# Phase one of a graph network kernel: two sums over product tiles part ways, and outputs, gates and messages move

## The chip, the cores and the metric

The kernel runs on one core of one Trainium2 chip. A core has five engines, each with its own queue of instructions worked off in order: TensorE (matmuls and transposes; PE in the profile, with its weight loads as PEld), VectorE (DVE), ScalarE (ACT), GpSimd (POOL, which here only issues gathers and scatters) and SyncE (SP, which only issues plain transfers). Engines wait for each other by semaphores. The metric is the time of one execution on the device, in microseconds (us); lower is better.

## The reference

There are 100,000 nodes with 32 features and 25,000 edges, sorted by their destination. Two layers follow each other, each on the normalized and rectified rows of the nodes. The first layer, where the change lies, computes for each edge a message from the rows of its two ends:

```python
h = 2.0 ** 0.5 * relu(emb @ W1 / 10.0 ** 0.5)
w = (h @ W2 / 16.0 ** 0.5).reshape(E, 7, MUL, MOUT)
s_out = PW_S * (xs . wa_s + INV_SQRT3 * (xv . y1) . wb_s)
g_out = PW_S * (xs . wa_g + INV_SQRT3 * (xv . y1) . wb_g)
v_out = PW_V * (three products of xs, xv, y1, y2 with wc, wd, we)
s_act = TANH_GAIN * tanh(s_out)
gates = TANH_GAIN * tanh(g_out)
edge_ftr = concat([s_act, gates[:, :, None] * v_out]) * norm[:, None]
return segment_sum(edge_ftr, edge_dst)
```

(The dots stand for the sums over 16 channels that the reference writes as einsums.) The second layer is an attention over the same edges. The result has the shape of the node rows.

## The kernel before, in words

**Layout.** Each of the 128 partitions holds T = 196 edges in a row. Phase one, the first layer, takes them in NG = 28 groups of GA = 7 tiles; a tile is one edge of each partition. The functions `group` of the four engines' blocks are unrolled in two parities (b = 0 and 1) and run once per group g. Nothing but these lists and the semaphores orders the work.

**What a group does.** GpSimd gathers the rows of both ends of each edge into `x_rows` (L688), 14 gathers a group, several groups ahead; `paced` holds a gather back until TensorE has made enough products. VectorE sums and centres the rows of group g + 2 (`row_sums` L1398, `centre` L1401, `variance` L1407), and normalizes those of group g + 1 (`normalize`, L1411 to L1426). ScalarE makes from them the first f16 parts (`first_parts`, L805) and VectorE the second (`second_part`, L1430). TensorE turns the units so made, in three chunks (`turn_units`, L1074); ScalarE copies each chunk to SBUF (`turned`, L810). `hidden` (L800) puts h of the group on SBUF.

For each tile t of group g TensorE makes a `product` of three matmuls (L1086, L1089, L1090) into one of two PSUM buffers, so that product t waits until tile t - 2 has been read. The tile is then multiplied by h into `prod` (the area `h1d_or_products`): by ScalarE in 16 activations for t = 2 and 5 (`multiply`, L822), by VectorE in one instruction for the others (`multiply`, L1444). `prod` is there once only; a tile of the next group overwrites that of this one.

The 16 channels of `prod` are summed on TensorE by matmuls with the identity, in `sum_tiles` (L1095). For tiles 0, 1 and 2 VectorE first adds the two halves of the channels (`halve`, L1437, into `first_half`, the area `halves_or_steps`); `sum_first` then sums these 8 channels (16 instructions of 144 columns in the profile, two to a matmul of the code), and `sum_rest` the 16 channels of tiles 3 to 6 (32 instructions of 192 columns). Both write the PSUM tile `sums`, whose view is `outs`. `outputs` on VectorE (L1515 to L1519) forms the vector part `vmix` from it, `gates` on ScalarE (L834) takes the tanh, and `messages` on VectorE (L1525 to L1534) multiplies them and runs the segmented scan. `keep_run` on ScalarE (L838) stores the running sums, and `flags` (L829) spreads the flags for the next scan.

**Order.** Before the change, TensorE runs both sums of group g - 1 behind product 2 of group g. `sum_first` waits there for the halved tiles and, since `sums` is overwritten, for gates and outputs of the group before. VectorE's list for a group is: multiply 0 and 1, normalize, row sums, the dense steps, centre, second_part, outputs(g - 1), multiply 3, halve, multiply 4, messages(g - 1), variance, multiply 6. ScalarE's is: the embedding, first_parts, multiply 2, squares, gates(g - 1), hidden, the first chunk of turned units, multiply 5, the second chunk, the roots (`deviation` L777 and `dense_deviation` L786, with a table load ahead of them), keep_run(g - 1), flags, the third chunk. A second table load stands ahead of the tanh.

**Dense slices.** Beside the edges, the rows of all nodes are normalized in slices, to be stored as the base of the output. `SLICE1` gives the groups that take a slice on: 16 of the 28 (0, 1, 3, 4, 6, 7, 9, 10, 12, 13, 15, 18, 19, 21, 23, 26). In such a group VectorE sums and centres the slice (`dense_sums` L1454, `dense_centre` L1457), ScalarE squares it (`dense_square`, L782), VectorE sums the squares (`dense_variance`, L1463) and ScalarE takes the root; in the group after, VectorE scales and adds it (L1469, L1474). SyncE loads and stores the slices, and at four marks stores the running sums (`store_runs`).

Behind phase one, a search for the edges' source sums (from L1594) and phase two, the attention (`group2`), follow; the change does not touch them.

The lines in which the sums wait:

```python
            def sum_first(g):
                pe.wait_ge(s_half, g + 1)
                if past(g, 0):
                    pe.wait_ge(s_tanh, g)
                    pe.wait_ge(s_vmix, g)
                sum_tiles(first_half, HID // 2, 0, FIRST).then_inc(s_sumA, 1)
```

Of the kernel before, what the change touches and what calls it, by code (L numbers as in the profile page):

```python
# [16 lines left out]
HID = 16  # L17
# [13 lines left out]
def build_gnn(nc, x, src, dst, attr10, attr3, weight, W1, W2, Wq, Wk, Wv, Wout, out):  # L31
    N = x.shape[0]
    E = src.shape[0]
    GA = 7
# [72 lines left out]
    with ctx:  # L107
# [409 lines left out]
        def past(g, n):  # L517

            return g > n

        def fits(g):

            return g < NG

        def spread(ap, axis, dims):
            full = [slice(None)] * (len(ap.shape) + 1)
            full[axis] = None
            return ap[tuple(full)].to_broadcast(dims)
# [203 lines left out]
        def _(act):  # L732
# [70 lines left out]
            def first_parts(n):  # L803
                act.wait_ge(s_h, n + 1)
                nc.scalar.copy(slots[:, :, 0:2, :], spread(hflat, 2, [P, UNITS * GA, 2, VU])).then_inc(s_hi, 1)  # L805
# [7 lines left out]
            def multiply(g, b, t):  # L813
                act.wait_ge(s_tens, g * GA + (t + 1))
                if past(g, 0):
                    if t < FIRST:
                        act.wait_ge(s_half, g)
                    else:
                        act.wait_ge(s_sumB, g)
                bank = tens[(b + t) % 2][:, :].rearrange("p (a c) -> p a c", a=2)  # L820
                for j in range(HID):
                    last = nc.scalar.activation(prod[:, 2 * t:2 * t + 2, j, :], bank[:, :, j * OG:(j + 1) * OG],  # L822
                                                ACT.Copy, scale=hid[:, b, t, j:j + 1])
                last.then_inc(s_tact, 1)
# [7 lines left out]
            def gates(g):  # L832
                act.wait_ge(s_vmix, g + 1)
                nc.scalar.activation(gate[:, 0], outs[:, :, 0:VU], ACT.Tanh).then_inc(s_tanh, 1)  # L834

            def keep_run(g, b):
                act.wait_ge(s_run, g + 1)
                nc.scalar.copy(cols(run, g), runT[:, b, :, 1:].rearrange("p f t -> p t f")).then_inc(s_runc, 1)  # L838
# [17 lines left out]
            def group(k, b):  # L856

                g = k * 2 + b
                next1, next2 = fits(g + 1), fits(g + 2)
                if next1:  # L860
                    take_emb(g + 1)
                    first_parts(g + 1)
                if next2:
                    stage_emb(g + 2)
                multiply(g, b, BY_ACT[0])
                if next2:
                    square(g + 2)
                if g in SLICE1:
                    dense_square(SLICE1[g])
                if past(g, 0):  # L870
                    gates(g - 1)
                if next1:
                    hidden(g + 1, 1 - b)
                    turned(g + 1, 1 - b, range(1))
                multiply(g, b, BY_ACT[1])
                if next1:
                    turned(g + 1, 1 - b, range(1, 2))
                if next2:
                    deviation(g + 2)
                if g in SLICE1:  # L880
                    dense_deviation(SLICE1[g])
                if past(g, 0):
                    keep_run(g - 1, 1 - b)
                flags(g, b)
                if next1:
                    turned(g + 1, 1 - b, range(2, NCH))
# [9 lines left out]
                group(k, 1)  # L896
            group(NP - 1, 0)
            group(NP - 1, 1)
            gates(NG - 1)
            keep_run(NG - 1, 1)  # L900

# [117 lines left out]
        def _(pe):  # L1019
# [73 lines left out]
            def sum_tiles(terms, n, a, b):  # L1093
                for j in range(n):
                    mm = nc.tensor.matmul(sums[:, a * OUTS:b * OUTS].rearrange("p (c o) -> p c o", o=OG), ident[:],  # L1095
                                          terms[:, :, j, :], start=(j == 0), stop=(j == n - 1))
                return mm

            def sum_first(g):
                pe.wait_ge(s_half, g + 1)  # L1100
                if past(g, 0):
                    pe.wait_ge(s_tanh, g)
                    pe.wait_ge(s_vmix, g)
                sum_tiles(first_half, HID // 2, 0, FIRST).then_inc(s_sumA, 1)

            def sum_rest(g):
                pe.wait_ge(s_tfree, (g + 1) * NDV)
                pe.wait_ge(s_tact, (g + 1) * NACT)
                sum_tiles(prod[:, 2 * FIRST:], HID, FIRST, GA).then_inc(s_sumB, 1)

            def group(k, b):
                g = k * 2 + b
                more = fits(g + 1)
                product(g, b, 0)
                product(g, b, 1)
                if more:
                    turn_emb(g + 1)
                product(g, b, 2)
                if past(g, 0):
                    sum_first(g - 1)  # L1120
                    sum_rest(g - 1)
                product(g, b, 3)
                if more:
                    hidden_product(g + 1)
                    turn_units(g + 1, 1 - b, range(1))
                product(g, b, 4)
                if more:
                    turn_units(g + 1, 1 - b, range(1, 2))
                product(g, b, 5)
                if more:  # L1130
                    turn_units(g + 1, 1 - b, range(2, NCH))
                product(g, b, 6)

            turn_emb(0)
            hidden_product(0)
# [5 lines left out]
                group(k, 1)  # L1141
            group(NP - 1, 0)
            group(NP - 1, 1)
            sum_first(NG - 1)
            sum_rest(NG - 1)

            def search(c, pairs):
                pe.wait_ge(s_S, c + 1)
# [108 lines left out]
        def _(dve):  # L1257
# [182 lines left out]
            def multiply(g, b, t):  # L1440
                dve.wait_ge(s_tens, g * GA + (t + 1))
                if t == 0:
                    dve.wait_ge(s_hid, g + 1)
                v.tensor_tensor(  # L1444
                    prod[:, 2 * t:2 * t + 2],
                    tens[(b + t) % 2][:, :].rearrange("p (a c) -> p a c", a=2)[:, :, 0:HID * OG].rearrange(
                        "p a (j o) -> p a j o", o=OG),
                    hid[:, b, t, :][:, None, :, None].to_broadcast([P, 2, HID, OG]), ALU.mult).then_inc(s_tfree, 1)


            def dense_sums(d, dsum=dstat[0:DP, 0, :]):
                pieces = 1 if d == ND - 1 else 0
                dve.wait_ge(s_xl[d % 2], (d // 2 + 1 + pieces) * 16)
                v.tensor_reduce(dsum, xin[0:DP, d % 2], AX, ALU.add)  # L1454
# [57 lines left out]
            def outputs(g, b):  # L1512

                dve.wait_ge(s_sumB, g + 1)
                v.tensor_tensor(vmix[:], spread(outs[:, :, VU:OG], 3, [P, GA, MOUT, 3]),  # L1515
                                spread(cols(unit, g), 2, [P, GA, MOUT, 3]), ALU.mult)
                v.tensor_copy(msgT[:, :, 0:1], runT[:, 1 - b, :, GA:])
                v.drain()
                v.tensor_tensor(vmix[:], vmix[:], outs[:, :, OG:].rearrange("p t (k w) -> p t w k", k=3), ALU.add  # L1519
                                ).then_inc(s_vmix, 1)  # L1520
# [20 lines left out]
            def group(k, b):  # L1541

                g = k * 2 + b
                next1, next2 = fits(g + 1), fits(g + 2)
                multiply(g, b, 0)
                multiply(g, b, 1)
                if next1:
                    normalize(g + 1)
                if next2:
                    row_sums(k + 1, b)  # L1550
                if g - 1 in SLICE1:
                    dense_scale(SLICE1[g - 1])
                    dense_add(SLICE1[g - 1])
                else:
                    v.drain()
                if next2:
                    centre(g + 2)
                if g in SLICE1:
                    dense_sums(SLICE1[g])
                if next1:  # L1560
                    second_part(g + 1)
                if g in SLICE1:
                    v.drain()
                    dense_centre(SLICE1[g])
                if past(g, 0):
                    outputs(g - 1, 1 - b)
                multiply(g, b, 3)
                halve(g)
                multiply(g, b, 4)
                if past(g, 0):  # L1570
                    messages(g - 1, 1 - b)
                if next2:
                    variance(g + 2)
                if g in SLICE1:
                    dense_variance(SLICE1[g])
                multiply(g, b, 6)

            group(0, 0)
            group(0, 1)
# [2 lines left out]
                group(k, 1)  # L1582
            group(NP - 1, 0)
            group(NP - 1, 1)
            outputs(NG - 1, 1)
            messages(NG - 1, 1)

# [315 lines left out]
```

## Time and profile before

| | us |
|---|---|
| median of 3 runs | 1173.68 (1172.63 to 1173.85) |
| the profiled execution | 1173.05 |
| its span, first to last instruction | 1171.2 |
| TensorE busy | 784.3 (67%) |
| VectorE busy | 936.1 (80%) |
| ScalarE busy | 834.7 (71%) |
| GpSimd busy | 800.7 (68%) |
| granted TensorE clock, mean | 0.79 of full speed |

The busy times are sums over the whole span; no engine is busy throughout, and the stages have different limits, so the shares don't say what bounds a stage. The profile's further views do: the chain of waits follows the work that ended last back from instruction to instruction; the waits say which engine stood idle for whom; the timeline lists an engine's instructions with start and length, runs of the same instruction merged (x16), and the idle time before them in brackets. A start-to-start distance is often shorter than an instruction's length, since an engine's instructions overlap at their ends. The granted clock of TensorE is either 0.50 (1.2 GHz) or 1.00 (2.4 GHz) of full speed; a stretch in which it changes shows a value between.

### The profile page before, as it was taken

What the parts mean: (1) busy time and instruction counts of PE and PEld (TensorE: products, weight loads), DVE (VectorE), ACT (ScalarE), POOL (GpSimd) and SP (SyncE); (2) the same over time, 40 slices, a digit from 0 to 9 for tenths busy, and PEclk for the clock granted to TensorE, in tenths of its full rate; (3) what the DMA queues carried; (4) which work ended last, traced back from release to release, by engine and by line L of the source; (5) the groups of instructions that cost most, each with busy time, mean ns of one, the idle gap of its engine ahead of it and who ended that gap; (6) DMA issues with size and microseconds to landing.
All of it is one profiled execution on the core that took longest, in us unless ns stands there. A gap on an engine that the chain in (4) does not pass through costs nothing.

```text
span 1171.2 us, 15651 instructions
## 1 busy us (share of the span) xinstructions
PE 784.3 (67%) x4467; PEld 588.5 (50%) x4467; DVE 936.1 (80%) x1754; ACT 834.7 (71%) x2399; POOL 800.7 (68%) x796
## 2 busy tenths in 40 slices
PE   1267878787878787878863423344777777777753
PEld 0145757575757665666742212222455565655542
DVE  6578888888887778787648778887799999999982
ACT  0448787888878887888755467776687787887860
POOL 6777777777777767772006777777777777766653
PEclk9866778787878787878775555555899999999986
DMA  5122121213121113111025344453000000000000
GB/s 118 42 48 57 35 62 28 63 28 92 37 65 26 33 27 92 27 31 37 8 96 203 94 125 119 118 134 89 15 13 11 12 11 12 11 11 9 10 8 7
DMA packets 41914, 60.37 MB, mean 52 GB/s; under 512 B 18705, under 2 KB 32325, under 8 KB 41572
## 3 DMA queue, kind: packets, MB, share of 16 engines
q1 hardware_dynamic: 13464, 46.79, 12.9%
q0 software_dynamic: 25184, 12.32, 6.6%
q8 instruction: 37, 0.61, 0.2%
q10 hardware_dynamic: 3180, 0.26, 0.2%
q14 instruction: 49, 0.40, 0.1%
HBM read 40.33 MB, written 19.37 MB: 51 GB/s over the span
## 4 chain that ended last, share of the span: by engine, by line
PE 27%; DVE 26%; ACT 15%; DVEq 14%; DMA 7%; issue 6%; POOL 5%; SPq 0%; POOLq 0%
PE sums L1095 20%; ACT features_or_rows L978 7%; POOL x_rows L688 5%; DVEq L1794 5%; DMA out_dram<-xin 3%; DMA xin<-in_x 3%; DVE halves_or_steps L1437 3%; ACT L967 3%; DVE run L1783 3%; DVE tens L1755 2%; DVE h1d_or_products L1444 2%; DVEq L1526 2%; ACT run L969 2%; DVE dstat L1463 2%; PE tens L1086 2%
## 5 line engine op out<-in xcount | busy, mean ns | idle before, releaser
L715 POOL DMA_INDIRECT out_dram<-agg_or_stacks,scatter_index x196 | 192.8, 983 | 84.1 <-issue 59.3
L688 POOL DMA_INDIRECT x_rows<-in_x,src_index x196 | 198.6, 1013 | 75.3 <-issue 48.8
L708 POOL DMA_INDIRECT agg_or_stacks<-run_sums,sum_row_index x196 | 202.0, 1030 | 64.5 <-issue 59.1
L688 POOL DMA_INDIRECT x_rows<-in_x,dst_index x196 | 202.6, 1034 | 59.7 <-issue 58.5
L822 ACT ACTIVATE h1d_or_products<-tens,hid 128x48 f32<-128x48 f32 x896 | 176.8, 345 | 9.4 <-PE tens L1090 9.3
L1095 PE MATMUL sums<-h1d_or_products,ident 128*128 128x192 f32 x896 | 154.6, 332 | 0.0
L1095 PEld LDWEIGHTS sums<-h1d_or_products,ident 128*128 128x128 f32 x896 | 151.4, 197 | 0.0
L1444 DVE TENSOR_TENSOR h1d_or_products<-tens,hid 128x768 f32<-128x768 f32 x140 | 130.6, 950 | 6.8 <-PE tens L1090 6.6
L978 ACT ACTIVATE features_or_rows<-stack_turned,is_last 128x132 f32<-128x132 f32 x196 | 85.9, 519 | 54.1 <-DVE stack_turned L1765 54.1
L1158 PE MATMUL sums<-one_column,halves_or_steps 128*128 128x1 f16 x112 | 22.1, 197 | 130.9 <-DVE halves_or_steps L1594 96.1
L1095 PE MATMUL sums<-halves_or_steps,ident 128*128 128x144 f32 x448 | 109.3, 432 | 0.0
L1095 PEld LDWEIGHTS sums<-halves_or_steps,ident 128*128 128x128 f32 x448 | 101.3, 315 | 3.3
L1158 PEld LDWEIGHTS sums<-one_column,halves_or_steps 128*128 128x128 f16 x112 | 14.2, 127 | 152.1 <-DVE halves_or_steps L1594 95.9
L1227 PE MATMUL turnB<-features_or_rows,ident 128*128 128x132 f32 x448 | 60.9, 292 | 39.5 <-ACT features_or_rows L978 39.5
L1227 PEld LDWEIGHTS turnB<-features_or_rows,ident 128*128 128x128 f32 x448 | 55.4, 199 | 47.8 <-ACT features_or_rows L978 47.8
L805 ACT CAST agg_or_stacks<-agg_or_stacks 128x1120 f16<-128x1120 f32 x28 | 31.5, 1125 | 60.2 <-DVE agg_or_stacks L1426 60.2
L1086 PE MATMUL tens<-w_of_scalars,agg_or_stacks 96*128 96x384 f16 x98 | 38.5, 393 | 46.0 <-DVE h1d_or_products L1444 31.0
L1086 PE MATMUL tens<-w_of_scalars,stack_turned 96*128 96x384 f16 x98 | 39.4, 402 | 43.8 <-DVE h1d_or_products L1444 27.9
L911 ACT ACTIVATE below<-sums,bias_of_src 128x196 bf16<-128x196 f32 x112 | 46.4, 419 | 24.7 <-PE sums L1160 24.6
L1765 DVE TENSOR_TENSOR_SCAN stack_turned<-run,tens 128x1024 f32<-128x1024 f32 x28 | 63.2, 2259 | 0.0
L1515 DVE TENSOR_TENSOR vmix<-sums,features_or_rows 128x168 f32<-128x168 f32 x28 | 9.3, 332 | 67.1 <-PE sums L1095 67.1
L1772 DVE TENSOR_TENSOR dsqr<-stack_turned,small 128x896 f32<-128x896 f32 x28 | 49.1, 1754 | 0.1
(331 smaller groups left out, 2261.4 us busy)
## 6 DMA issues: line engine op xcount, KB each, us to landing
src_everywhere<-src_by_columns SPq DMA_DIRECT2D x14, 896.0 KB
xin<-in_x SPq DMA_DIRECT2D x27, 449.5 KB
out_dram<-xin SPq DMA_DIRECT2D x27, 449.5 KB
x_rows<-in_x,src_index POOLq DMA_INDIRECT x196, 2.7
x_rows<-in_x,dst_index POOLq DMA_INDIRECT x196, 2.8
run<-run_sums SPq DMA_DIRECT2D x1, 3136.0 KB, 10.3
agg_or_stacks<-run_sums,sum_row_index POOLq DMA_INDIRECT x196, 3.3
out_dram<-agg_or_stacks,scatter_index POOLq DMA_INDIRECT x196, 2.1
```

The source lines that it names most:

```text
L688: nc.gpsimd.indirect_dma_start(xs[:, t, side, :], None, x, bass.IndirectOffsetOnAxis(ap=idx[:, t:t + 1], axis=0)).then_inc(s_gath[g % LEAD ...
L708: nc.gpsimd.indirect_dma_start(aggr[:, t, :], None, rs, bass.IndirectOffsetOnAxis(ap=ridx[:, t:t + 1], axis=0)).then_inc(s_rsg[t // GA], 16)
L715: nc.gpsimd.indirect_dma_start(out, bass.IndirectOffsetOnAxis(ap=sidx[:, t:t + 1], axis=0), aggr[:, t, :], None, bounds_check=N - 1, oob_i ...
L822: last = nc.scalar.activation(prod[:, 2 * t:2 * t + 2, j, :], bank[:, :, j * OG:(j + 1) * OG], ACT.Copy, scale=hid[:, b, t, j:j + 1])
L978: last = nc.scalar.activation(head_rows[:, t, :], numer[:, b, :, 1 + t], ACT.Copy, scale=last_of_first[:, g * GA + t:g * GA + t + 1])
L1086: nc.tensor.matmul(bank[:, 0:HID * OG], stackT[b][:, TURNS * t, :], w_s[:].rearrange("c j o -> c (j o)"), start=True, stop=True)
L1095: mm = nc.tensor.matmul(sums[:, a * OUTS:b * OUTS].rearrange("p (c o) -> p c o", o=OG), ident[:], terms[:, :, j, :], start=(j == 0), stop= ...
L1227: nc.tensor.matmul(head_sum, ident[:], head_rows[:, t, :], start=(t == 0), stop=(t == GA))
L1444: v.tensor_tensor(prod[:, 2 * t:2 * t + 2], tens[(b + t) % 2][:, :].rearrange("p (a c) -> p a c", a=2)[:, :, 0:HID * OG].rearrange("p a (j ...
L1765: v.tensor_tensor_scan(numer[:, b, 0:HF].rearrange("p n t -> p (n t)"), decay[:, b, 0:HF].rearrange("p n t -> p (n t)"), terms.rearrange(" ...
L1772: v.tensor_tensor(heads_out, numer[:, b, 0:HF, 1:].rearrange("p (h f) t -> p h t f", h=HEADS), spread(den_rec, 3, [P, HEADS, GA, FEAT]), A ...
L1794: v.drain()
```

## The change

On TensorE the two sums part: `sum_rest(g - 1)` stays behind product 2 and now comes first, with the waits for gates and outputs of the group before; `sum_first(g - 1)` goes behind product 5. Products 4, 5 and 6 move ahead of one chunk of turns each. On VectorE `outputs(g - 1)` moves to the end of the group, behind multiply 6 and `halve`; multiply 3 waits for `sum_rest` itself and moves ahead of `second_part` and `dense_centre`; `messages` are those of group g - 2. On ScalarE `gates(g - 2)` come first in the group and `keep_run(g - 2)` takes the place of `keep_run(g - 1)`; `first_parts` moves behind multiply 2. Behind the last group the two groups still open are finished.

```diff
@@ scalar: group @@
+                if past(g, 1):
+                    gates(g - 2)
                 if next1:
                     take_emb(g + 1)
-                    first_parts(g + 1)
                 if next2:
                     stage_emb(g + 2)
                 multiply(g, b, BY_ACT[0])
+                if next1:
+                    first_parts(g + 1)
                 if next2:
                     square(g + 2)
                 if g in SLICE1:
                     dense_square(SLICE1[g])
-                if past(g, 0):
-                    gates(g - 1)
...
-                if past(g, 0):
-                    keep_run(g - 1, 1 - b)
+                if past(g, 1):
+                    keep_run(g - 2, b)
                 flags(g, b)
...
+            gates(NG - 2)
+            keep_run(NG - 2, 0)
             gates(NG - 1)
             keep_run(NG - 1, 1)
@@ tensor @@
             def sum_rest(g):
                 pe.wait_ge(s_tfree, (g + 1) * NDV)
                 pe.wait_ge(s_tact, (g + 1) * NACT)
+                if past(g, 0):
+                    pe.wait_ge(s_tanh, g)
+                    pe.wait_ge(s_vmix, g)
                 sum_tiles(prod[:, 2 * FIRST:], HID, FIRST, GA).then_inc(s_sumB, 1)
+
+            def sum_first(g):
+                pe.wait_ge(s_half, g + 1)
+                sum_tiles(first_half, HID // 2, 0, FIRST).then_inc(s_sumA, 1)
...
                 product(g, b, 2)
                 if past(g, 0):
-                    sum_first(g - 1)
                     sum_rest(g - 1)
                 product(g, b, 3)
+                product(g, b, 4)
                 if more:
                     hidden_product(g + 1)
                     turn_units(g + 1, 1 - b, range(1))
-                product(g, b, 4)
+                product(g, b, 5)
+                if past(g, 0):
+                    sum_first(g - 1)
                 if more:
                     turn_units(g + 1, 1 - b, range(1, 2))
-                product(g, b, 5)
+                product(g, b, 6)
                 if more:
                     turn_units(g + 1, 1 - b, range(2, NCH))
-                product(g, b, 6)
...
+            sum_rest(NG - 1)
             sum_first(NG - 1)
-            sum_rest(NG - 1)
@@ vector @@
             def outputs(g, b):
 
                 dve.wait_ge(s_sumB, g + 1)
+                dve.wait_ge(s_sumA, g + 1)
...
                 if g in SLICE1:
                     dense_sums(SLICE1[g])
+                if past(g, 0):
+                    dve.wait_ge(s_sumB, g)
+                multiply(g, b, 3)
                 if next1:
                     second_part(g + 1)
                 if g in SLICE1:
                     v.drain()
                     dense_centre(SLICE1[g])
-                if past(g, 0):
-                    outputs(g - 1, 1 - b)
-                multiply(g, b, 3)
-                halve(g)
                 multiply(g, b, 4)
-                if past(g, 0):
-                    messages(g - 1, 1 - b)
+                if past(g, 1):
+                    messages(g - 2, b)
                 if next2:
                     variance(g + 2)
                 if g in SLICE1:
                     dense_variance(SLICE1[g])
                 multiply(g, b, 6)
+                halve(g)
+                if past(g, 0):
+                    outputs(g - 1, 1 - b)
+                else:
+                    v.drain()
...
+            messages(NG - 2, 0)
+            v.drain()
             outputs(NG - 1, 1)
             messages(NG - 1, 1)
```

## Rows read from the trace of the kernel before

**Rows 1.** Chain of waits in order of time, phase one: start us, us, what.

```profile
90.05 1.36 DVE halves_or_steps L1437
...
291.29 8.68 PE sums L1095 x48
...
308.43 0.48 PE tens L1086
...
310.44 9.33 PE sums L1095 x48
...
588.52 1.36 DVE halves_or_steps L1437
```

**Rows 2.** Timeline of VectorE, groups 12 and 13: start us, us, instruction, [idle before].

```profile
301.98 1.36 DVE L1437 TENSOR_TENSOR halves_or_steps<-h1d_or_products 128x1152 f32<-128x1152 f32 x1 [0.16 <-issue]
...
305.80 0.60 DVE L1407 TENSOR_REDUCE stat<-agg_or_stacks 128x14 f32<-128x448 f32 x1
...
317.36 0.73 DVE L1430 TENSOR_TENSOR agg_or_stacks<-agg_or_stacks 128x560 f16<-128x560 f32 x1
318.18 1.12 DVE L1457 SCALAR_TENSOR_TENSOR dcen<-xin,dstat 124x928 f32<-124x928 f32 x1
319.80 0.33 DVE L1515 TENSOR_TENSOR vmix<-sums,features_or_rows 128x168 f32<-128x168 f32 x1 [0.50 <-PE sums L1095]
...
320.56 0.95 DVE L1444 TENSOR_TENSOR h1d_or_products<-tens,hid 128x768 f32<-128x768 f32 x1
321.67 1.39 DVE L1437 TENSOR_TENSOR halves_or_steps<-h1d_or_products 128x1152 f32<-128x1152 f32 x1 [0.16 <-issue]
```

**Rows 3.** Waits over the whole span: who waited <- for whom: us, times, longest.

```profile
DVE vmix L1515 <- PE sums L1095: 67.1, 26, 7.2
...
POOL x_rows L688 <- PE tens L1090: 23.8, 39, 3.1
```

**Rows 4.** Timeline of ScalarE, groups 12 and 13.

```profile
302.61 3.17 ACT L822 ACTIVATE h1d_or_products<-tens,hid 128x48 f32<-128x48 f32 x16 [0.33 <-PE tens L1090]
...
306.53 1.28 ACT L777 ACT_TABLE_LOAD   x1
...
308.04 0.30 ACT L786 ACTIVATE dstat<-dstat,eps 124x29 f32<-124x29 f32 x1
...
309.01 0.89 ACT L810 COPY stack_turned<-turnB 96x896 f16<-96x896 f16 x1
...
319.33 0.98 ACT L782 ACTIVATE dsqr<-dcen 124x928 f32<-124x928 f32 x1 [1.37 <-DVE dcen L1457]
...
321.62 0.26 ACT L834 ACTIVATE gate<-sums 128x112 f32<-128x112 f32 x1
321.78 0.35 ACT L800 ACTIVATE hid<-small,gain_of_hidden 128x112 f32<-128x112 f32 x1
322.02 0.90 ACT L810 COPY agg_or_stacks<-turnA 96x896 f16<-96x896 f16 x1
```

**Rows 5.** Timeline of TensorE, group 13.

```profile
314.37 5.39 PE L1095 MATMUL sums<-h1d_or_products,ident 128*128 128x192 f32 x32
319.60 0.33 PE L1086 MATMUL tens<-w_of_scalars,stack_turned 96*128 96x384 f16 x1
...
319.97 0.23 PE L1090 MATMUL tens<-w_of_vectors,stack_turned 48*128 48x128 f16 x1
...
320.44 0.56 PE L1074 MATMUL turnA<-identh,agg_or_stacks 128*96 128x128 f16 x7
```

**Rows 6.** Timeline of TensorE, the first wide matmuls of one sum.

```profile
562.34 1.17 PE L1095 MATMUL sums<-h1d_or_products,ident 128*128 128x192 f32 x3
```

**Rows 7.** TensorE in stretches: us, PE busy (x), granted clock, DMA share, GB/s.

```profile
307.50:308.00 0.50, 0.00 (x0) 0.59 0.05 6
...
314.00:314.50 0.50, 0.50 (x4) 0.59 0.00 0
```

**Rows 8.** Timeline of VectorE, the step behind phase one.

```profile
603.61 1.13 DVE L1594 TENSOR_SCALAR halves_or_steps<-src_everywhere,first_dst 128x1792 f16<-128x1792 f32 x1
```

## What the change will do: the prediction

> **What bounds the kernel now.** The change touches phase one alone, 28 groups of seven tiles. The chain of waits was read first. From the first sum over the tiles on, every group shows the same loop: the 48 identity matmuls of the two sums run unbroken on TensorE for 8.68 or 9.33 us, then VectorE reads the outputs, multiplies tile 3, halves, multiplies tile 4, forms the messages and multiplies tile 6, and only then can TensorE make the products that stand ahead of the next sums [rows 1]. Group 12's halving starts at 301.98, group 13's at 321.67: a period of 19.69 [rows 2]. From group 1's halving at 90.05 to group 27's at 588.52 there are 26 periods in 498.5 us, 19.17 each [rows 1]. The waits say what VectorE loses in it: 67.1 us ahead of the outputs, for the sums [rows 3]. They also show a second limit close by: GpSimd, which gathers the rows, waited for TensorE only 39 times for 23.8 us, and a gap of 0.3 lies between any two of its gathers, so 23.8 - 39 x 0.3 = 12.1 us is all that a faster loop could win before the gathers pace it.
>
> **The new loop.** The edit takes the outputs away from the end of the sums, which is meant to free VectorE. But it also closes a loop through ScalarE. I follow it from the moment T at which multiply 3 of a group starts, using durations of groups 12 and 13. Two kinds of group differ: 16 with a dense slice that is summed and centred in the group ("dense" below), 12 without.
>
> Dense group: multiply 3 takes 0.95; second_part and its drain 0.82 (317.36 to 318.18); dense_centre 1.12 [rows 2]. That is T + 2.9. dense_square stands on ScalarE ahead of hidden and of the first copy of turned units, and waits for it: 0.98, then hidden 0.24 (321.78 to 322.02), the copy 0.90 [rows 4]: T + 5.0. Multiply 5 comes behind these in ScalarE's order. From its start to the end of the third copy of turned units ScalarE has one unbroken list, with the square-root table and both roots, the kept run and the flags in it: 302.61 to 309.01 + 0.89 = 7.29 [rows 4]: T + 12.3. Only now come the tanh table (1.28, as the load in the rows) and the gates (0.26), T + 13.85, since gates(g - 1) is the first thing of ScalarE's next group. They are not late on account of their input: outputs(g - 1) end at about T + 10. sum_rest(g) now carries the wait for those gates, so it starts there; behind it in TensorE's queue stands product 3, and behind that product 3's multiply, which is the next T. Product 3 and two handovers cost 0.65 (319.60 to 319.97 + 0.23, and 0.05) [rows 5]. So a dense period is 14.5 + the length of sum_rest.
>
> Group without a slice: multiply 3 0.95, second_part 0.73, the turn of seven units 0.56 [rows 5] (the copy waits for it, not for a dense step), the copy 0.90, then 7.29 less 0.2 for the dense root, then 1.28, 0.26, 0.65 and about 0.05 for a handover: 12.45 + sum_rest.
>
> Other chains were walked against it. VectorE's from T: what it did from the halving at 301.98 to the sums at 310.44 is 8.5 [rows 1, 2]; with the outputs (0.76), multiply 3, second_part and dense_centre moved in front that is 12.1 to the end of product 2, less than 13.85. sum_first between product 5 and product 6 delays multiply 6 by 1 to 2 us in groups without a slice, which ends under their 11.8 too. The gathers need less than now, since the loop slows. First_parts moves behind multiply 2 and still ends ahead of its reader. SP's store of kept runs waits one group longer for its run; its next store and load are needed a group later, and nothing waits for them: zero.
>
> **The length of sum_rest.** Its 32 wide matmuls took from 314.37 to 319.60, 5.23 us, at full clock, 0.163 each [rows 5]; at half the clock I count twice that, 0.32, which fits the 1.17 of three of them there (two starts and a last one of about 0.53) [rows 6]. Bounds: 5.2 if all are fast, 10.3 if all are slow. Now the 16 narrow ones go first and take the slow part: the granted clock fell from 1.00 to 0.50 at about 307.6, after a stretch in which TensorE mostly waited, and rose at about 314.4, 6.0 us after the unbroken run had begun with product 1 at 308.43 [rows 1, 7]. The other stretch of 48 is 0.65 shorter, so it was slow for 1.3 less, 4.7. After the edit TensorE has little but products 0, 1 and 2 (about 2 us of work) between T + 6 and T + 13.85, so I take it to be at 1.2 GHz when sum_rest starts; the run begins with sum_rest itself. With 5.4 us slow (the middle of 4.7 and 6.0), half of that is lost: 5.2 + 2.7 = 7.9. sum_first then runs with the clock still up: 16 x 0.75 (144 columns against 192) x 0.163 = 1.95, beside VectorE's work.
>
> The 48 matmuls take 8.68 or 9.33 [rows 1] where 5.2 + 1.95 = 7.15 would do at full clock: 1.5 to 2.2 lost in a group, 41 to 59 us in 27 of them, before the edit already. The Trainium skill (TensorE: Matmul & The Clock Gate, "Part 1: The HAM clock gate") says that for modelling the ramp penalty is under 1% of a typical kernel's span; by that rule all slow sums after the edit would cost under 11.7 us (an estimate from the page), where I count 27 x 2.7 = 73. What the rows lose today speaks against it here.
>
> **Sum.** Dense: 14.5 + 7.9 = 22.4. Without: 12.45 + 7.9 = 20.35. Between group 1 and group 27 lie 15 and 11 of them: 336.0 + 223.9 = 559.9, against 498.5: +61.4. Start: in group 1 second_part, dense_centre and the outputs no longer stand ahead of multiply 3: -2.6 (0.73 + 1.12 + 0.76). Tail: now multiply 3 of group 27 starts 1.11 ahead of the halving at 588.52 and the search step at 603.61 [rows 8] ends the phase, 16.2 us. After: multiply 3 0.95, halving, multiply 4 and messages 3.82 (301.98 to 305.80 [rows 2]), multiply 6 0.95, outputs 0.76, and 0.8 of handovers and drains: 7.3; gates 0.3; sum_rest(27) 7.9; sum_first(27) 2.0; then outputs 0.76, gates 0.26, messages 1.5 (3.82 less a halving and a multiply) and 0.7 of handovers and drains: 20.7, +4.5. All behind that, search and phase two, only shifts. 61.4 - 2.6 + 4.5 = +63. The profiled execution took 1173.05 (span 1171.2); it becomes 1236. The median of the runs, 1173.68, is 0.6 higher, less than the working can tell.
>
> **Rivals.** (1) Faster: the clock stays up through the gap ahead of sum_rest. Then sum_rest takes 5.2, the periods are 19.7 and 17.65, 489.7 in all: -8.8 - 2.6 + 1.8 = -9.6, 1163. It decides where a sum loses under 9.6 / 27 = 0.36 us to the slow clock. For it: TensorE's work is spread more evenly. Against: the clock fell in each stretch of mostly waiting that I looked at [rows 7], and the new one is longer. (2) No change: the clock is down but rises early, and each sum loses 0.43: 1163.5 + 27 x 0.43 = 1175. For it: a product or two ahead of the sum may start the rise. Against: both stretches of 48 lost more, with two products ahead of them [rows 1]. The skill's rule above gives this time too. (3) Faster: the loop through ScalarE does not close as I walked it, and VectorE runs free of the sums. Then the gathers pace the phase: -12.1, 1161. For it: the 67.1 us are real. Against: every link of the loop is a wait or an order in the code, and together they have no slack. (4) Slower still: sum_first falls into the slow clock too (1.95 more, of which 1.2 shows in each of 11 groups, and 2 in the tail) and the slow part of sum_rest lasts 7 us instead of 5.4 (0.8 x 27): 1236 + 15 + 22 = 1273.
>
> **Numbers.** The forecast's branch 0.78, rival 1 0.07, rival 2 0.04, rival 3 0.04, rival 4 0.07. Faster by over 0.2% (about what a measurement of this kernel can tell from no change): 0.11; within: 0.04; slower: 0.85. In the forecast's branch the slow part may be 3 us (27 x 1.2 less: 1204) or 7 (1258); with the unknown handovers I give 1200 to 1262, the same with the other cases, as these hold 0.2 together.
>
> **What would show it.** Right: the waits ahead of sum_rest name the gates; VectorE waits for TensorE ahead of multiply 3, more in groups without a slice; ScalarE waits for dense_centre ahead of dense_square; multiply 3 follows itself by 22 and 20 us; the first matmuls of sum_rest are at half clock, sum_first is not; the waits for gathered rows vanish. Wrong: sum_rest starting right behind product 2, 32 matmuls in 5.3 us, or a period under 19.2.

## The result, and the profile after

The changed kernel takes 1229.69 us (median; 1229.28 to 1232.05), the kernel before in the same comparison 1172.67: a ratio of 1.049, with a 95% interval of 1.0479 to 1.0501. It was forecast slower, at 1236, with 1200 to 1262 as the range. The profiled execution took 1228.38 us (span 1226.6), 55.3 more than that of before; the forecast for it was +63.

All of the loss lies in phase one. It now ends, with the start of the search step, at 660.86 us where it ended at 603.61 [rows 8]: +57.3. What follows takes 1.9 less than before. VectorE's timeline of the changed kernel, the first instruction of the search step:

```profile
660.86 1.13 DVE L1605 TENSOR_SCALAR halves_or_steps<-src_everywhere,first_dst 128x1792 f16<-128x1792 f32 x1
```

The waits of the changed kernel, over the whole span (who waited <- for whom: us in total, times, longest):

```profile
DVE h1d_or_products L1448 <- PE tens L1093: 134.3, 43, 6.1
...
ACT dsqr L782 <- DVE dcen L1461: 97.6, 19, 6.6
...
POOL x_rows L688 <- PE tens L1093: 85.4, 60, 4.7
...
PE sums L1098 <- ACT gate L834: 42.3, 26, 3.8
```

The wait that the change set out to remove, VectorE's 67.1 us for the sums ahead of the outputs [rows 3], is gone from this list (one of 7.7 us is left, behind the last group). In its place VectorE waits 134.3 us for products ahead of a multiply, 111 of it ahead of multiply 3 (on average 3.9 in a group with a slice, 4.4 in one without). TensorE waits 26 times for the gates ahead of sum_rest, which it did not before. ScalarE waits for dense_centre, 86.9 of the 97.6 us within phase one. GpSimd, which before hardly waited, now waits 85.4 us for products: the gathers no longer press.

The chain of waits of the changed kernel through group 12, a group with a slice (start us, us, what), shows one turn of the loop from multiply 3 to multiply 3:

```profile
322.06 0.96 DVE h1d_or_products L1448
323.01 0.65 DVEq L1571
...
323.75 1.12 DVE dcen L1461
...
325.80 0.34 ACT hid L800
326.13 0.79 ACT stack_turned L810
326.92 3.02 ACT h1d_or_products L822 x16
329.94 0.79 ACT stack_turned L810
...
330.74 1.28 ACT L777
...
333.32 0.80 ACT stack_turned L810
...
334.14 1.28 ACT L834
...
335.43 0.27 ACT gate L834
335.70 0.25 issue
335.95 7.09 PE sums L1098 x32
343.04 0.16 PE tens L1089
...
343.58 0.96 DVE h1d_or_products L1448
```

Read it as a list of links, each released by the one above; dots stand for links left out. Multiply 3 starts at 322.06 and again at 343.58. Between them: second_part, dense_centre, then ScalarE alone from about 325 to 335.7 (square, hidden, first chunk, multiply 5, second chunk, square-root table, roots, kept run, flags, third chunk, tanh table, gate), then sum_rest and product 3. The square of dense_centre is not a link of this chain, which names an instruction of VectorE's queue (DVEq) there; ScalarE's timeline shows it, and its wait, at that place:

```profile
324.91 0.98 ACT L782 ACTIVATE dsqr<-dcen 124x928 f32<-124x928 f32 x1 [6.49 <-DVE dcen L1461]
```

The outputs, which the gates read, were done 3.3 us ahead of the gate, at 331.79 + 0.33 = 332.12 in VectorE's timeline: the gate is late because of its place in ScalarE's list.

```profile
331.79 0.33 DVE L1524 TENSOR_TENSOR vmix<-vmix,sums 128x168 f32<-128x168 f32 x1
```

TensorE's timeline of the changed kernel, in the groups around it, shows where the time stands in its queue:

```profile
311.36 0.32 PE L1089 MATMUL tens<-w_of_scalars,agg_or_stacks 96*128 96x384 f16 x1 [2.23 <-DVE h1d_or_products L1448]
...
313.42 8.10 PE L1098 MATMUL sums<-h1d_or_products,ident 128*128 128x192 f32 x32 [1.47 <-ACT gate L834]
...
324.67 2.23 PE L1098 MATMUL sums<-halves_or_steps,ident 128*128 128x144 f32 x16
...
333.76 0.28 PE L1093 MATMUL tens<-w_of_vectors,stack_turned 48*128 48x128 f16 x1
335.95 7.09 PE L1098 MATMUL sums<-h1d_or_products,ident 128*128 128x192 f32 x32 [1.90 <-ACT gate L834]
```

The 32 wide matmuls, 5.39 long in [rows 5], take 8.10 and 7.09; the 16 narrow ones take 2.23. The stretches of TensorE around the first of these sums (us, PE busy (x), granted clock, DMA share, GB/s) say why:

```profile
312.00:313.00 1.00, 0.00 (x0) 0.50 1.05 432
313.50:314.00 0.50, 0.50 (x2) 0.50 1.23 484
...
318.00:318.50 0.50, 0.50 (x3) 0.50 0.00 0
318.50:319.00 0.50, 0.50 (x4) 0.67 0.24 33
320.00:321.00 1.00, 1.00 (x8) 1.00 0.03 4
324.00:326.00 2.00, 2.00 (x19) 1.00 0.07 9
```

The clock is at half speed, 1.2 GHz, while TensorE waits for the gates, and rises some 5.4 us into the sum (313.42 to about 318.8); in the second sum quoted it rises 3.4 us after the start. The narrow sum runs at full speed. Before, it was the narrow one that met the slow clock [rows 7].

The page's groups of the sums in the changed kernel, all 28 groups together:

```profile
L1098 PE MATMUL sums<-h1d_or_products,ident 128*128 128x192 f32 x896 | 212.0, 412 | 42.3 <-ACT gate L834 42.3
...
L1098 PE MATMUL sums<-halves_or_steps,ident 128*128 128x144 f32 x448 | 73.9, 327 | 0.0
```

A wide sum is busy 212.0 / 28 = 7.6 us on average. The slow clock has moved for the most part from the narrow matmuls to the wide ones, which stand in the loop; 7 of the 28 narrow sums still take 3.84 to 3.90 us, the others 2.12 to 2.23.

### The profile page after: what moved, and what is told of

The parts are those of the page before. It is cut to its first block, busy times and chain, and to the rows that moved or that the text cites. A ratio compares the mean times of both kernels' runs of the same rounds, so it can differ in the third digit from the quotient of the medians.

```text
span 1226.6 us, 15706 instructions
## 1 busy us (share of the span) xinstructions
PE 792.9 (65%) x4467; PEld 608.5 (50%) x4467; DVE 931.4 (76%) x1754; ACT 830.3 (68%) x2397; POOL 789.1 (64%) x796
## 4 chain that ended last, share of the span: by engine, by line
ACT 32%; PE 22%; DVE 19%; DVEq 11%; DMA 6%; issue 5%; POOL 3%; SPq 0%; POOLq 0%
PE sums L1098 18%; ACT features_or_rows L981 7%; ACT h1d_or_products L822 6%; DVEq L1805 5%; POOL x_rows L688 3%; DMA xin<-in_x 3%; DMA out_dram<-xin 3%; ACT L970 3%; ACT L834 3%; ACT L777 3%; DVE run L1794 2%; DVE h1d_or_products L1448 2%; DVE tens L1766 2%; ACT stack_turned L810 2%; ACT agg_or_stacks L810 2%
## 5 line engine op out<-in xcount | busy, mean ns | idle before, releaser
L708 POOL DMA_INDIRECT agg_or_stacks<-run_sums,sum_row_index x196 | 199.4, 1017 | 64.8 <-issue 59.1
L1098 PE MATMUL sums<-h1d_or_products,ident 128*128 128x192 f32 x896 | 212.0, 412 | 42.3 <-ACT gate L834 42.3
L688 POOL DMA_INDIRECT x_rows<-in_x,dst_index x196 | 195.0, 995 | 59.7 <-issue 59.1
L1448 DVE TENSOR_TENSOR h1d_or_products<-tens,hid 128x768 f32<-128x768 f32 x140 | 130.7, 951 | 134.3 <-PE tens L1093 134.3
L1098 PEld LDWEIGHTS sums<-h1d_or_products,ident 128*128 128x128 f32 x896 | 204.5, 253 | 46.0 <-issue 42.6
L782 ACT ACTIVATE dsqr<-dcen 124x928 f32<-124x928 f32 x28 | 27.3, 976 | 97.6 <-DVE dcen L1461 97.6
L1231 PEld LDWEIGHTS turnB<-features_or_rows,ident 128*128 128x128 f32 x448 | 55.4, 199 | 48.1 <-ACT features_or_rows L981 48.1
L1098 PE MATMUL sums<-halves_or_steps,ident 128*128 128x144 f32 x448 | 73.9, 327 | 0.0
L1098 PEld LDWEIGHTS sums<-halves_or_steps,ident 128*128 128x128 f32 x448 | 67.5, 220 | 1.8
L1089 PE MATMUL tens<-w_of_scalars,agg_or_stacks 96*128 96x384 f16 x98 | 34.5, 352 | 43.6 <-DVE h1d_or_products L1448 27.8
L1089 PE MATMUL tens<-w_of_scalars,stack_turned 96*128 96x384 f16 x98 | 33.9, 346 | 39.1 <-DVE h1d_or_products L1448 25.8
```

The lines of the kernel that those rows point to most:

```text
L688: nc.gpsimd.indirect_dma_start(xs[:, t, side, :], None, x, bass.IndirectOffsetOnAxis(ap=idx[:, t:t + 1], axis=0)).then_inc(s_gath[g % LEAD ...
L708: nc.gpsimd.indirect_dma_start(aggr[:, t, :], None, rs, bass.IndirectOffsetOnAxis(ap=ridx[:, t:t + 1], axis=0)).then_inc(s_rsg[t // GA], 16)
L1089: nc.tensor.matmul(bank[:, 0:HID * OG], stackT[b][:, TURNS * t, :], w_s[:].rearrange("c j o -> c (j o)"), start=True, stop=True)
L1231: nc.tensor.matmul(head_sum, ident[:], head_rows[:, t, :], start=(t == 0), stop=(t == GA))
L1448: v.tensor_tensor(prod[:, 2 * t:2 * t + 2], tens[(b + t) % 2][:, :].rearrange("p (a c) -> p a c", a=2)[:, :, 0:HID * OG].rearrange("p a (j ...
```

## The experiments

Two questions were open: whether the loop through ScalarE is what sets the period, and whether the slow clock is what makes sum_rest long. Theory A is that of the prediction. Line numbers of the six kernels are their own. Each kernel was timed beside the kernel before, which took 1172.10 us beside the first four and 1170.78 beside the last two, where it took 1172.67 beside the changed kernel; so differences from the changed kernel hold to some 2 us.

**The gates alone.** On ScalarE the gates of group g - 1 move from the first place of the next group to the place behind the second chunk.

```diff
-                if past(g, 1):
-                    gates(g - 2)
                 if next1:
                     take_emb(g + 1)
...
                     turned(g + 1, 1 - b, range(1, 2))
+                if past(g, 0):
+                    gates(g - 1)
                 if next2:
                     deviation(g + 2)
```

> The changed kernel, with the gates of group g - 1 moved up on ScalarE from the first place of the next group to the place behind the second chunk of turned units, ahead of the roots; nothing else differs. Theory A (the gates are the last wait ahead of sum_rest, and the loop has no slack): the 42.3 us that TensorE waits for the gates ahead of the sums in the changed kernel go, product 2 ends last in their place, and the time falls by 30 to 42 us, to 1187 to 1200. Theory B (VectorE's list, with outputs and halving behind multiply 6, sets the period, and the gates only happen to come at the same time): the wait changes its name, the time stays within 6 us of 1230.

Measured: 1182.86 us, 1.0071 (1.0045 to 1.0097) times the kernel before: 46.8 less than the changed kernel. That is a little more than theory A's 30 to 42, and far from theory B's 6. The 42.3 us were thus true waiting and not a coincidence. sum_rest now starts straight behind product 2, as theory A said, in all groups but the last, whose sum stands behind the loop. The waits of this kernel in phase one:

```profile
DVE h1d_or_products L1447 <- PE tens L1092: 74.4, 43, 5.7
ACT dsqr L782 <- DVE dcen L1460: 53.8, 15, 5.7
...
ACT gate L834 <- DVE vmix L1523: 22.8, 18, 9.1
```

VectorE's wait for products falls from 132.8 us in phase one to 74.4 (55 of it ahead of multiply 3), and ScalarE's for dense_centre from 86.9 to 53.8. The period from multiply 3 to multiply 3 falls by 1.8 us in the groups with a slice and in those without alike. ScalarE now waits for the outputs (22.8 us, 18 times) where TensorE waited for the gates.

**The two steps alone.** second_part and dense_centre go back ahead of multiply 3.

```diff
-                if past(g, 0):
-                    dve.wait_ge(s_sumB, g)
-                multiply(g, b, 3)
                 if next1:
                     second_part(g + 1)
                 if g in SLICE1:
                     v.drain()
                     dense_centre(SLICE1[g])
+                if past(g, 0):
+                    dve.wait_ge(s_sumB, g)
+                multiply(g, b, 3)
                 multiply(g, b, 4)
```

> The changed kernel, with second_part and dense_centre back ahead of multiply 3 on VectorE, in the time in which it now waits for product 3. Theory A (dense_square, hidden, the first copy of turned units and multiply 5 on ScalarE all hang on these two steps, and through them the gates): ScalarE's 86.9 us of waiting for dense_centre shrink to under 30, the first copy comes 2.4 us earlier after multiply 3 in the 15 groups with a slice and 0.7 in the 11 others, and the time falls by 30 to 44 us, to 1186 to 1200. Theory B: VectorE's list is as long as before and comes in the same place of the loop, so at most the 1.9 us of the two steps in front of multiply 4 go, where VectorE waited anyhow: 1200 to 1230, with the wait of TensorE for the gates unchanged at about 42 us.

Measured: 1182.21 us, 1.0076 (1.005 to 1.0103) times before: 47.5 less than the changed kernel, again slightly more than theory A had. Its waits in phase one:

```profile
DVE h1d_or_products L1448 <- PE tens L1093: 69.0, 34, 7.6
...
PE sums L1098 <- ACT gate L834: 37.2, 26, 3.8
ACT dsqr L782 <- DVE dcen L1461: 23.6, 15, 2.2
```

This is the more telling of the two. TensorE still waits 37.2 us for the gates; that wait is not what shrank. The loop that ends in it became shorter, because the square on ScalarE no longer hangs on a step behind multiply 3 (23.6 us of waiting instead of 86.9 in phase one). The groups show it: with a slice the period falls from 21.9 us to 19.2 on average, without one, where second_part alone has moved, from 20.5 to 19.6. A wait's size alone does not tell what the loop would give back.

**Both.** The two edits above in one kernel.

> Both of the two edits before in one kernel. Theory A: what is last is then VectorE's chain from multiply 3 to product 2 and the sum behind it: 0.95 + 0.87 + 1.7 + 0.5 + 1.0 + 1.0 + 1.5 + 0.75 + 0.95 + 1.0 to the end of product 2, 7.4 for sum_rest, 0.65 to the next multiply 3, some 18.3 us in a group, or the 18.6 at which gathers can be made: 26 periods of 18.6 are 484 where the kernel before took 498, so 1160 to 1172, under the kernel before. Theory B: no better than the better of the two alone.

Measured: 1166.72 us, 0.9935 (0.9911 to 0.9959) times before: 63 us under the changed kernel, and 5 under the kernel before (0.65%), a small gain. The two gains of 47 do not add, since each edit shortens the same loop until something else is last. What that is, the waits of phase one say:

```profile
POOL x_rows L688 <- issue: 92.9, 305, 0.3
...
DVE stat L1401 <- DMA x_rows<-in_x,dst_index: 22.4, 12, 4.0
...
POOL x_rows L688 <- PE tens L1092: 7.6, 25, 0.3
```

GpSimd's gathers again stand 0.3 apart and wait for nothing else: none of its 25 waits for TensorE is longer than 0.3. All 392 gathers take from 5.71 to 536.00 us, 18.9 us for the 14 of a group, and the period from multiply 3 to multiply 3 is 18.8 on average. VectorE waits 22.4 us for gathered rows in phase one, where it waited 8.9 us in the kernel before. Phase one ends at 599.42. That the gathers are the bound is read from these rows, not shown by an experiment: a kernel with fewer or cheaper gathers was not tried. The chain of waits through phase one has 15.4% of its time in gathers and 25.0% in the sums, which still end last in many groups; the wide ones still take 7.0 us there, so the slow clock costs this kernel too, and these two edits together with filler were not tried.

**Filler for the clock.** The changed kernel with small matmuls that nothing reads, to keep TensorE busy while it waits.

```diff
+            def keep_busy(g, b, n):
+                pe.wait_ge(s_turned, g * NCH + 2)
+                for _ in range(n):
+                    nc.tensor.matmul(turn[(b + 1) % 2][:, 0:P], ident[:], ident[:], start=True, stop=True)
...
+                keep_busy(g, b, 14)
                 product(g, b, 2)
                 if past(g, 0):
+                    keep_busy(g, b, 14)
                     sum_rest(g - 1)
```

> The changed kernel, with 14 small matmuls that nothing reads (identity by identity, 128 columns) ahead of product 2 and 14 ahead of sum_rest, where TensorE now waits. Theory A: sum_rest takes 7.1 to 8.3 us only because the clock is at half speed when it starts; if the filler holds the clock up it takes 5.3, and the time falls by up to 26 x 2.1 = 55 us, to about 1175; if the clock falls all the same, the sums start up to 1.5 us later in groups where the filler runs slow, and the time stays or grows by up to 30 us, with the sums at 6 to 8 us. Rival C (the ramp costs under 1% of the span, by the row of the skill): a change of under 12 us with the clock at 1.00 throughout.

Measured: 1257.71 us, 1.0711 (1.0686 to 1.0737) times before. The time alone would fit theory A's second branch (up to 30 us more), but not for its reason: there the sums were to stay at 6 to 8 us. No theory had what happened: the sums became fast and the kernel slower, because the filler was twice as long as meant. TensorE's timeline of this kernel:

```profile
321.29 3.29 PE L1117 MATMUL turnB<-ident 128*128 128x128 f32 x28
...
324.94 3.39 PE L1117 MATMUL turnB<-ident 128*128 128x128 f32 x28
328.17 5.37 PE L1098 MATMUL sums<-h1d_or_products,ident 128*128 128x192 f32 x32
```

Each matmul of f32 in the code is two instructions on the chip, so 14 are 28 and last 3.3 us, in a wait of 1.5 to 2. The filler itself ended last. The sum behind it took 5.37, and so did all others but that of the last group, which has no filler ahead of it. So the first half of the theory holds (busy ahead, fast sum); the time decides nothing.

**Three short fillers.** Six such matmuls at three places; the third, behind the last chunk of turns, writes a free part of the sums' bank and lets the outputs wait for it (there sum_first itself signals nothing any more; the filler's last matmul does).

```diff
+                pe.wait_ge(s_turned, g * NCH + 2)
+                keep_busy(free)
                 product(g, b, 2)
                 if past(g, 0):
+                    keep_busy(free)
                     sum_rest(g - 1)
...
                     turn_units(g + 1, 1 - b, range(2, NCH))
+                if past(g, 0):
+                    keep_busy(sums[:, 3 * P:4 * P]).then_inc(s_sumA, 1)
```

> The changed kernel with six small matmuls that nothing reads at each of three places where TensorE waits: behind the last chunk of turns, ahead of product 2 and ahead of sum_rest. Each is some 1.4 us at full clock by the run before (0.116 an instruction, two to a matmul), less than the 1.5 to 1.9 us of wait at its place. Theory A: the clock stays up, sum_rest takes 5.2 in place of 6.9 to 8.4, and the time falls by 26 x 2.2 = 57 us, to 1168 to 1180. Rival C (the slow clock costs little, and the waits set the time): under 12 us from 1230. If the clock still falls in a part of the groups: in between, with sums of two lengths.

Measured: 1182.87 us, 1.0108 (1.0085 to 1.0131) times before, 46.8 under the changed kernel: four fifths of the 57, and far from rival C's 12. More work on TensorE, whose results nothing reads, made the kernel 3.8% faster than the changed one. TensorE's timeline of this kernel:

```profile
317.06 5.44 PE L1098 MATMUL sums<-h1d_or_products,ident 128*128 128x192 f32 x32 [0.68 <-ACT gate L834]
...
325.66 3.90 PE L1098 MATMUL sums<-halves_or_steps,ident 128*128 128x144 f32 x16
...
337.42 5.37 PE L1098 MATMUL sums<-h1d_or_products,ident 128*128 128x192 f32 x32
```

All 28 wide sums took 5.37 to 5.44. What is missing to 57: sum_rest at 337.42 started straight behind the filler, without a wait for the gates, so there the gates were not last any more; so it was in 18 of the 27 sums ahead of the last. Narrow sums in the slow clock (3.90 here) are no part of it: there are 7 of them, as many as in the changed kernel.

**One part undone: the split.** sum_first goes back in front of sum_rest.

```diff
                 if past(g, 0):
+                    sum_first(g - 1)
                     sum_rest(g - 1)
                 product(g, b, 3)
...
                 product(g, b, 5)
-                if past(g, 0):
-                    sum_first(g - 1)
```

> The changed kernel with one part undone: sum_first goes back in front of sum_rest behind product 2, with the wait for gates and outputs; outputs, gates, messages and all else stay where the change put them. Theory A: the split itself was a gain in the loop, since 16 of the 48 matmuls left it; with them back the sums take 9.2 in place of 7.5 and end that much later in every group, 26 x 1.7 = 44 us more, while multiply 6 no longer waits behind sum_first, which was not last: 1262 to 1282. Theory D (moving sum_first behind product 5 is itself a cause of the loss): the time falls under 1225.

Measured: 1269.22 us, 1.0838 (1.082 to 1.0857) times before, 39.5 more than the changed kernel: theory A's 1262 to 1282, not theory D's gain. The 48 matmuls stand in the loop again, as its chain of waits shows:

```profile
305.05 9.40 PE sums L1098 x48
314.45 0.16 PE tens L1089
```

So the split is the good part of the change, worth 40 us in the new order; the places of the gates and of the two steps cost more than it brings, 63 us together by the third experiment.

## Why the prediction was right

**The loop.** The chain of the changed kernel has the links that were forecast, in their order; dense_square, which the chain skips, stands at its place in ScalarE's timeline. Moving two of them, one edit at a time, took 47 us off each time. Of the forecast times after multiply 3: T + 2.9 for the end of dense_centre was 2.8 (323.75 + 1.12 - 322.06), T + 13.9 for the start of sum_rest was 13.9. VectorE's own chain to product 2 was put at 12.1 and measured 12.0 (product 2 ended at 333.76 + 0.28 = 334.04), so it was indeed not last.

**The length of sum_rest.** Put at 7.9, between 5.2 and 10.3; the page gives 7.6 on average, instructions' ends included. The groups with a slice were to take 22.4 and took 21.9 on average (15 periods, 20.5 to 23.0); those without 20.35, and took 20.5 (11 periods, 20.1 to 20.7). Together 553.9 us from multiply 3 of group 1 (86.9) to that of group 27 (640.76), where 559.9 was forecast: +55.4 instead of +61.4. The slow stretch was taken as 5.4 us; in the 26 sums of these groups the clock rose 2.9 to 6.0 us after their start. From start to the next product the two sums quoted took 7.93 (313.42 to 321.35) and 6.93 (335.95 to 342.88), so that they lost 2.7 and 1.7; all 26 took 7.45 on average and lost some 2.2, not 2.7. This term was 0.45 too large in a group, 12 us in all. The rest of the loop was 14.5 in the groups with a slice, as forecast, but 12.9 in those without, 0.5 more than the 12.45 forecast, which gives 6 us back. That the total came within 8 us of the result is thus in part luck: two errors of opposite sign.

**Start and tail.** -2.6 and +4.5 were forecast; multiply 3 of group 1 starts at 86.9 instead of 88.94, -2.0, and from multiply 3 of group 27 to the search step it is 20.1 instead of 16.2, +3.9. Behind phase one "only shifts" was off by 1.9.

**The clock.** That it would be down when sum_rest starts was inferred from one fall and one rise; the changed kernel shows it. Of the same 26 sums 22 start at half clock; in the other four the clock falls 0.1 to 0.7 us after the start. The short fillers show what it costs there: at least 47 us, 3.8% of the time. The Trainium skill's figure for the ramp, the time at half clock until the clock rises (TensorE: Matmul & The Clock Gate, "Part 1: The HAM clock gate": under 1% of a typical kernel's span) does not hold for this kernel, which pays the ramp in each of its groups.

**The rivals.** 1 and 2 (the clock stays up, or rises early) fall with the 7.6. Rival 3 (VectorE runs free, the gathers pace) did not happen in the changed kernel, but it is close to what the third experiment reached, 1166.72 where the rival gave 1161. Rival 4 (the narrow sum slow too) did not happen in the two groups quoted, but it did with 7 of the 28 narrow sums; in the three groups without a slice among them (17, 20 and 25) the rest of the loop was 13.6 instead of 12.7. That is 2.5 us in all, where the rival had 15.

**Of the experiments' expectations,** two came out some 4 us better than the range, one 3 us short of it, two within it, and the long filler's time within a branch whose reason did not hold.

## What to carry to other kernels

When a result is moved off the end of one wait, follow what reads it all the way round to where its buffer is written again: here the gates, though a whole group later, became the last link, since their place in ScalarE's list lay behind everything else. Ask of each step in such a loop whether it needs to stand behind the wait at all; two that did not cost as much as the late gates. And a burst of matmuls that follows a stretch in which TensorE mostly waited can run its first microseconds at half the clock, as the wide sums did here: if it is what others wait for, keep the array busy ahead of it with filler shorter than the wait. Putting the narrow sums in front again, where they took the slow clock but stood in the loop, was no help here: it cost 39.5 us.

## What was not expected of the hardware

In the kernel with three short fillers the clock fell inside a narrow sum that had begun at full clock. Its stretches (us, PE busy (x), granted clock, DMA share, GB/s):

```profile
322.00:324.00 2.00, 1.88 (x12) 1.00 0.28 47
324.00:325.00 1.00, 0.30 (x5) 1.00 0.26 63
325.00:326.00 1.00, 1.00 (x11) 0.97 0.34 80
326.00:327.00 1.00, 1.00 (x6) 0.50 0.26 99
```

TensorE had waited 0.83 us for second_part until 324.70, was busy without a break from there, and dropped to 1.2 GHz at about 326 all the same; the narrow sum took 3.90 instead of 2.23. This is not peculiar to the fillers. In the changed kernel the clock falls inside six of the seven slow narrow sums, as in this one (its timeline, and the stretch in which it begins):

```profile
431.10 3.88 PE L1098 MATMUL sums<-halves_or_steps,ident 128*128 128x144 f32 x16
```

```profile
431.00:432.00 1.00, 1.00 (x7) 0.73 0.09 16
```

The wait of 0.83 us for second_part stands ahead of nearly every narrow sum of both kernels, of the fast ones too (in the changed kernel at 323.7, where the sum took 2.23), so that wait alone does not decide it; what does was not found. What the rows do show is that a fall can come in the middle of unbroken work, so that its price stands in another instruction than the first behind a wait.
